# Attention on one Trainium2 core: one key-pair addition per step instead of four, its product a step later, and two releases for the probability buffers

## What was changed

The pair addition of a step is one GpSimd operation over all four heads (128x2048), after the step's last exponential. Its product with ones is a unit of its own, U, which stands third in a step and belongs to the step two before; V keeps parts 0 and 1, which move to the places of the old parts 1 and 2. `pv_done` now counts part 1 and a new semaphore `sums_done` counts U; ScalarE waits for `pv_done` and for the pair addition of two steps before, GpSimd for `sums_done` of two steps before. The six-piece chain on VectorE moves one maximum later, apart from the last piece.

```diff
         scores_done, exp_done, pair_done = sem("scores_done"), sem("exp_done"), sem("pair_summed")
         max_scored, max_done = sem("max_scored"), sem("max_done")
         e_ready, x_turned, xt_copied = sem("minus_max_ready"), sem("minus_max_turned"), sem("max_rows_copied")
-        pv_done, o_summed, o_taken, sums_taken = sem("pv_done"), sem("o_summed"), sem("o_taken"), sem("sums_taken")
+        pv_done, sums_done, o_taken, sums_taken = sem("pv_done"), sem("sums_done"), sem("o_taken"), sem("sums_taken")
         some_ready, rec_ready = sem("reciprocal_ready"), sem("reciprocal_rows_ready")
         on_ready, oh_ready, ol_ready = sem("o_norm_ready"), sem("o_hi_ready"), sem("o_lo_ready")
         o_stored = [sem(f"o_stored{i}") for i in range(2)]
...
 
         AHEAD = 26
         OWN = MU - AHEAD
-        STEP = "SMVSMVSMSVM"
+        STEP = "SMUSMVSMSVM"
         TURN_OWN, TURN_NEXT = 2, 6
 
         def units(step):
 
 
-            count, out = {"S": 0, "M": 0, "V": 0}, []
+            count, out = {"S": 0, "M": 0, "V": 0, "U": 0}, []
             for kind in STEP:
                 i = count[kind]
                 count[kind] += 1
...
                         out.append(("Y", 1))
                     if i == 1 and step == TURN_NEXT:
                         out.append(("X", 0))
+                elif kind == "U":
+                    out.append(("U", step - 2))
                 else:
                     out.append(("V", (step - 1, i)))
             return out
 
         FULL = [u for s in range(STEPS) for u in units(s)]
-        RINGED = [u for u in FULL if u[0] != "V"]
+        RINGED = [u for u in FULL if u[0] not in "UV"]
         PREPARE = [("M", i) for i in range(MU // 2)] + [("X", 0)] + [("M", i) for i in range(MU // 2, AHEAD)]
         FROM = -len(PREPARE) % RING
         assert len(RINGED) % RING == 0 and OWN <= GH * TURN_OWN and OWN + MU // 2 <= GH * TURN_NEXT
...
                     for h in range(GH):
                         last = nc.tensor.matmul(oacc[h * DK:(h + 1) * DK], v[buf][:, kt, h * DK:(h + 1) * DK], prob[:, s % 2, h, part],
                                                 tile_position=(0, h * DK), start=(kt == 0), stop=(kt == KT - 1))
-                    if kt == KT - 1:
-                        last.then_inc(o_summed, 1)
-                else:
-                    pe.wait_ge(pair_done, SU * t + GH * (s + 1))
-                    if kp == 0:
-                        pe.wait_ge(sums_taken, 2 * t + hf)
-                    for h in range(GH):
-                        last = nc.tensor.matmul(dacc[h * DK:(h + 1) * DK], k.ones[:], pair[:, s % 2, h],
-                                                tile_position=(0, h * DK), start=(kp == 0), stop=(kp == KP - 1))
-                    last.then_inc(pv_done, 1)
+                    if part == 1:
+                        last.then_inc(pv_done, 1)
+
+            def sums_of(s, t):
+
+                hf, kp = divmod(s, KP)
+                pe.wait_ge(pair_done, STEPS * t + s + 1)
+                if kp == 0:
+                    pe.wait_ge(sums_taken, 2 * t + hf)
+                for h in range(GH):
+                    last = nc.tensor.matmul(dacc[h * DK:(h + 1) * DK], k.ones[:], pair[:, s % 2, h],
+                                            tile_position=(0, h * DK), start=(kp == 0), stop=(kp == KP - 1))
+                last.then_inc(sums_done, 1)
 
             def body(t, u, buf, first, prepare):
                 at = 0
...
                             product(s, part, t, buf)
                         elif not first:
                             product(STEPS - 1, part, t - 1, (buf - 1) % NB)
+                        continue
+                    if kind == "U":
+                        if i >= 0:
+                            sums_of(i, t)
+                        elif not first:
+                            sums_of(STEPS + i, t - 1)
                         continue
                     if kind in "MX" and not prepare:
                         continue
...
 
 
             pe.sem_inc(pv_done, STEPS + 2)
+            pe.sem_inc(sums_done, STEPS + 2)
             pe.sem_inc(scores_done, 2 * SU)
 
             pe.wait_ge(k.group0_loaded, 16 * STACK_LOADS)
...
                     turn((n + FROM) % RING, i, 0)
             pe.wait_ge(loaded[0], 16 * LOADS)
             steps(pe, body)
-            for part in range(3):
+            sums_of(STEPS - 2, GROUPS - 1)
+            for part in range(2):
                 product(STEPS - 1, part, GROUPS - 1, (GROUPS - 1) % NB)
+            sums_of(STEPS - 1, GROUPS - 1)
             pe.wait_ge(exp_done, SU * (GROUPS + 1))
             out.tensor(nc, pe, k, banks, {6: (o_taken, 2 * GROUPS), 7: (sums_taken, 2 * GROUPS)})
 
         @block.gpsimd
         def _(pool):
             def body(t, u, buf, first, prepare):
-                for i in range(SU):
-                    s, h = divmod(i, GH)
-                    pool.wait_ge(exp_done, SU * (t + 1) + i + 1)
-                    nc.gpsimd.tensor_tensor(pair[:, s % 2, h], prob[:, s % 2, h, 0], prob[:, s % 2, h, 1], ALU.add).then_inc(pair_done, 1)
+                for s in range(STEPS):
+                    pool.wait_ge(exp_done, SU * (t + 1) + GH * (s + 1))
+                    pool.wait_ge(sums_done, STEPS * (t + 1) + s + 1)
+                    nc.gpsimd.tensor_tensor(pair[:, s % 2], prob[:, s % 2, :, 0], prob[:, s % 2, :, 1], ALU.add).then_inc(pair_done, 1)
 
             out.weight_maximum(nc, pool)
             for i in range(2):
...
 
                 n = 2 * t + hf
                 act.wait_ge(on_ready, n + 1)
-                act.wait_ge(o_summed, n + 1)
+                act.wait_ge(pv_done, STEPS + 2 + STEPS * t + (hf + 1) * KP)
                 nc.scalar.copy(osum[:], oacc[:]).then_inc(o_taken, 1)
 
             def high(hf, t):
...
             def body(t, u, buf, first, prepare):
                 at = 0
                 for kind, i in FULL:
-                    if kind == "V" or (kind in "MX" and not prepare):
+                    if kind in "UV" or (kind in "MX" and not prepare):
                         continue
                     slot = at % RING
                     at += 1
...
                         s, h = divmod(i, GH)
                         if h == 0:
                             act.wait_ge(pv_done, STEPS * (t + 1) + s + 1)
+                            if STEPS * t + s >= 2:
+                                act.wait_ge(pair_done, STEPS * t + s - 1)
                         if t == 2 and s < 2 and h == 1:
                             out.load_w(act, d, 0, s)
                         act.wait_ge(scores_done, SU * (t + 2) + i + 1)
...
 
             def sums_out(hf, t):
                 n = 2 * t + hf
-                dve.wait_ge(pv_done, STEPS + 2 + STEPS * t + (hf + 1) * KP)
+                dve.wait_ge(sums_done, STEPS + 2 + STEPS * t + (hf + 1) * KP)
                 nc.vector.transpose(sums[:].rearrange("p b j -> p (b j)"), dacc[:]).then_inc(sums_taken, 1)
 
             def invert(hf, t):
...
             def low_second(hf, t):
                 low(1, hf, t)
 
-            AFTER = {(1, 0): sums_out, (1, 2): invert, (2, 0): spread, (2, 2): normalize, (3, 1): low_first, (3, 3): low_second}
+            AFTER = {(1, 1): sums_out, (1, 3): invert, (2, 1): spread, (2, 3): normalize, (3, 2): low_first, (3, 3): low_second}
 
             def body(t, u, buf, first, prepare):
                 at = 0
...
                 for s in range(STEPS):
                     m = 0
                     for kind, i in units(s):
-                        if kind == "V":
+                        if kind in "UV":
                             continue
                         if kind in "MX" and not prepare:
                             m += kind == "M"
```

## The computation

```python
# x, ctx: (4, 1024, 512); Wq, Wk, Wv, Wo: (512, 512)
Q, K, V = proj(layernorm(x), Wq, bq), proj(ctx, Wk, bk), proj(ctx, Wv, bv)   # (4, 16, 1024, 32)
scores = einsum('bhqd,bhkd->bhqk', Q, K) / sqrt(32)
attn = softmax(where(mask == 0, -1e9, scores), axis=-1)
ctx2 = einsum('bhqk,bhkd->bhqd', attn, V)
x = x + tanh(g_xattn) * (merge_heads(ctx2) @ Wo.T + bo)
x = x + tanh(g_ffn) * ffn(layernorm(x))        # quantise, W1, gelu, quantise, W2
```

## Baseline

| What | Value |
|---|---|
| Time, median of 3 runs | 1515.57 us (1514.73 to 1516.78) |
| The profiled execution: its span | 1512.8 us |
| Busy in the span: TensorE, VectorE, GpSimd, ScalarE | 1399.2, 1262.4, 906.9, 898.5 us |
| Busy from 460 to 560 us, amid the attention: TensorE, VectorE, GpSimd, ScalarE | 99.39, 90.21, 82.14, 71.05 us |
| Pair additions on GpSimd, 128x512 f32 | 512, mean 1308 ns, 662.3 us |
| Maxima on VectorE, 128x1024 f32 | 512, mean 1215 ns, 610.2 us |
| Starts of the product with ones in consecutive steps | 500.24, 506.34, 512.87, 519.17, 525.42 us |
| Start of a step (its first scores), and of its first v product, third in the step | 507.63, 508.49 us |

### One profiled run, no edit

One profiled execution on the slowest core, in us unless ns is written; L12 is line 12 of the kernel. 1 busy time (PEld: TensorE's weight loads), 2 busy tenths in 40 slices (PEclk: granted clock), 3 DMA queues, 4 the chain that ended last, 5 costly groups with the idle time before them and its releaser, 6 DMA issues. The chain is left out here.

```text
span 1512.8 us, 34312 instructions
## 1 busy us (share of the span) xinstructions
PE 1399.2 (92%) x14598; PEld 578.3 (38%) x14598; DVE 1262.4 (83%) x1313; ACT 898.5 (59%) x1050; POOL 906.9 (60%) x697
## 2 busy tenths in 40 slices
PE   5999999779999999999999999999989869974997
PEld 2444444323333333333333343333334334431443
DVE  5877777588898989898989898989738889998886
ACT  4333233147777777767777767777764878763453
POOL 6421111068888888888888888888865579900100
PEclk9999999999999999999999999999999979996999
DMA  9665565761253123312331233120028526545885
GB/s 306 203 217 185 173 204 170 188 168 41 57 144 86 45 60 89 85 51 54 89 86 49 55 89 85 43 62 19 16 89 292 197 111 269 232 167 195 291 307 208
DMA packets 126925, 207.11 MB, mean 137 GB/s; under 512 B 11956, under 2 KB 65204, under 8 KB 125248
## 3 DMA queue, kind: packets, MB, share of 16 engines
q1 hardware_dynamic: 117504, 186.68, 39.9%
q10 hardware_dynamic: 5856, 9.44, 1.9%
q0 software_dynamic: 3424, 8.95, 1.8%
HBM read 124.29 MB, written 72.35 MB: 130 GB/s over the span
## 5 line engine op out<-in xcount | busy, mean ns | idle before, releaser
L763 POOL TENSOR_TENSOR x<-x 128x512 f32<-128x512 f32 x512 | 662.3, 1308 | 137.3 <-ACT x L817 133.3
L852 DVE TENSOR_REDUCE row_max<-ring 128x1 f32<-128x1024 f32 x512 | 610.2, 1215 | 79.8 <-PE ring L662 76.7
L817 ACT ACTIVATE x<-ring 128x1024 f32<-128x1024 f32 x512 | 513.9, 1024 | 227.6 <-PE ring L724 226.0
L686 PE MATMUL o_acc<-x,v 128*32 128x512 f32 x2048 | 264.6, 592 | 3.2 <-ACT x L817 2.3
L724 PE MATMUL ring<-ffn_w_int 128*32 128x512 f16 x2560 | 194.7, 380 | 2.5 <-DVE row_max L852 0.3
L662 PE MATMUL ring<-ffn_w_int 128*32 128x512 f16 x2560 | 193.8, 379 | 0.5
L695 PE MATMUL sum_acc<-x,ones 128*32 128x512 f32 x1024 | 132.2, 592 | 1.4 <-POOL x L763 1.4
L662 PE MATMUL ring<-x 128*32 128x512 f16 x1536 | 118.9, 390 | 12.6 <-DVE row_max L852 8.4
L1474 PE MATMUL down<-ffn_w_int,hq 128*128 128x512 bf16 x512 | 115.1, 386 | 16.0 <-ACT hq L1460 16.0
L1262 PE MATMUL hid<-xqT,ffn_w_int 128*128 128x512 bf16 x512 | 118.5, 386 | 9.4 <-ACT xqT L1292 8.3
L724 PEld LDWEIGHTS ring<-ffn_w_int 128*32 128x32 f16 x2560 | 63.0, 96 | 152.7 <-DVE row_max L852 78.1
(11 more groups left out here) (208 smaller groups left out, 2058.6 us busy)
## 6 DMA issues: line engine op xcount, KB each, us to landing
scratch_G<-gelu SPq DMA_DIRECT2D x56, 512.0 KB, 2.6
g_in<-scratch_G SPq DMA_DIRECT2D x28, 1024.0 KB, 5.9
x<-in_ctxT SPq DMA_DIRECT2D x8, 1024.0 KB, 7.2
x<-in_x SPq DMA_DIRECT2D x8, 1024.0 KB, 8.9
v<-scratch_V SPq DMA_DIRECT2D x16, 512.0 KB, 7.8
scratch_V<-x SPq DMA_DIRECT2D x28, 256.0 KB, 3.1
out<-x POOLq DMA_DIRECT2D x7, 1024.0 KB, 7.5
ffn_w_int<-scratch_QH SPq DMA_DIRECT2D x20, 256.0 KB, 4.1
```

Of the source, the lines that this page charges most:

```text
L686: last = nc.tensor.matmul(oacc[h * DK:(h + 1) * DK], v[buf][:, kt, h * DK:(h + 1) * DK], prob[:, s % 2, h, part], tile_position=(0, h * DK ...
L763: nc.gpsimd.tensor_tensor(pair[:, s % 2, h], prob[:, s % 2, h, 0], prob[:, s % 2, h, 1], ALU.add).then_inc(pair_done, 1)
L817: nc.scalar.activation(prob[:, s % 2, h], ring[slot][:], ACT.Exp, scale=SM_SCALE).then_inc(exp_done, 1)
L852: nc.vector.tensor_reduce(mraw[:, i:i + 1], ring[slot][:], AX.XY, ALU.max).then_inc(max_done, 1)
```

## On the chip

The kernel now needs 12.7% more time.

The changed kernel takes 1707.18 us (median of 4 runs, 1705.88 to 1712.45) against 1516.17 us before in the same session: ratio 1.1268, 95% interval 1.1249 to 1.1287, 191 us slower. The profiled execution has a span of 1704.6 us.

The account below looks back on a forecast made before the run. TensorE and VectorE were taken to share the limit where the change acts. 64 waits of 2.7 us, 173 us, less some 15 us of today's waits gave 1515.6 + 158 = 1673 us, between 1560 and 1710.

Parts of the forecast that it names:

- fewer and cheaper GpSimd operations bring nothing by themselves: GpSimd: four additions of about 1.28 us become one of some 4.54 us; no gain, since GpSimd isn't the limit.
- The price of the long addition: GpSimd's one 128x2048 addition per step: some 4.54 us, as an addition of that shape takes elsewhere.
- VectorE waits until GpSimd's running operation ends: VectorE operations with both inputs in SBUF wait for GpSimd's running operation; with 4.54 us operations, up to 4.5 us.
- two of the three operations would meet the addition and the first low half would not: Normalisation and second low half, after a step's last maximum, wait about 3.1 us each; the first low half falls into the gap.
- The sum of the holds: Two waits per four steps, 32 times, each lengthening its step by about 2.7 us: 173 us.
- The other term: Some 15 us subtracted for the waits that VectorE already has in the kernel before.
- 64 x 2.7 = 173 us, less some 15 us: Whole-kernel sum of added waits less today's waits: 158 us on top of 1515.6 us.
- The way to the faster side: GpSimd lets VectorE in, or both operations meet the gap; earlier normalisation waits vanish too: about 1508 us; faster 0.12.

## Afterwards

### Why the prediction was right in its mechanism and 34 us short

The main cause: GpSimd's single addition of a step lasts 4.57 us, and two VectorE operations, the normalisation and the second low half of the output, are held behind it in 29 of the 32 halves (each of the 16 groups of heads is worked in two halves of four steps). With these moved to where GpSimd is idle, and all else of the change kept, the kernel took 1498.54 us instead of 1707.18; with the addition split into four operations at the same point it took 1560.39 us. The holds cost about 178 us; TensorE's clock, which fell behind many of the idle stretches that they made, cost about 31 us more, against 15 us by which the kernel without these holds is faster than the kernel before: 194 us in sum, for 194 us over the 1513.45 us that the kernel before took beside these runs and 191 us over its 1516.17 us beside the changed kernel.

- That fewer and cheaper GpSimd operations bring nothing by themselves was a fair reading of the changed kernel: GpSimd's total fell by 78 us and the time rose by 191. The price of the long addition, taken from one of the same shape elsewhere, was 4.54 us; it measured 4.57 us.
- That VectorE waits until GpSimd's running operation ends, however long it is, held. The normalisation issued at 553.43 ended 0.54 us after a 4.56 us addition that had begun at 552.15. The Trainium skill, "SBUF — State Buffer", section "SBUF: two separate sides", says that a VectorE operation with two SBUF inputs and a GpSimd operation that reads SBUF share one pair of ports, which the first to start keeps for its whole instruction. By that rule the trace agrees, down to the end of the wait.
- That two of the three operations would meet the addition and the first low half would not, each with a wait of about 3.1 us, came out: in the changed kernel the normalisation took 3.81 us against 0.68 us unheld, a second low half at 564.06 us 3.15 against 0.48 us (others up to 3.5 us), and the first one 0.47 us. The sum of the holds came out by luck in part. The forecast took 64 holds that lengthen a step by 2.7 us each, 173 us, as if some of the 3.1 us were absorbed. Nothing much was: with the clock kept at 1.00 by extra matmuls a half took 30.64 us, against 24.50 us without holds, which is 3.07 us for each hold. But the merged addition held 58 operations, two in each of 29 halves, and 58 x 3.07 = 178 us. A count that was too high and a price that was too low nearly cancelled. The other term, 15 us less for the shorter waits of the kernel before, equals the 15 us by which the kernel without the 58 holds is faster than the one before; that difference also holds whatever else the change is worth.
- The step that failed is the sum, "64 x 2.7 = 173 us, less some 15 us": it lacked a term for TensorE's clock and treated the idle stretches as idle only. Behind 35 of the 58 held operations (26 of 29 normalisations, 9 of 29 second low halves) the granted clock was 0.55 to 0.63 for almost 4 us, and eight matmuls took up to 1.08 us for 0.61 us. Halves averaged 31.75 us, against 30.64 us in the kernel with extra matmuls and the clock at 1.00, and 30.60 us in the one half of the changed kernel in which the clock never fell: 28 x 1.11 = 31 us of the 34 us that were missing. The sum then closes to within a few us: 1498.54 + 178 + 31 = 1708 us, for 1707.18 us measured. Filling the idle time with repeated matmuls made the kernel 22 to 25 us faster; the rest up to 31 us is about what the added work cost in the first group, three of whose filled steps have no hold: the first normalisation began at 369.6 us there, for 364.0 us in the changed kernel. The Trainium skill, "TensorE: Matmul & The Clock Gate", section "HAM oscillation — how this bites in real kernels", describes a loop whose waits throttle the clock again in every round. The trace agrees in part, with VectorE in the place of the DMA: the clock fell again and again, but behind 35 of 58 waits and not behind all.
- The way to the faster side was named, that the operations meet the gap, with about 1508 us. It isn't what the change does, but with the normalisation and the second low half moved the kernel took 1498.54 us, 15 us or 1.0% under the kernel before, where the forecast had a gain of 8 us.

What stays open: how much of that 1.0% comes from the absence of the old, shorter holds (0.47 us on the normalisation, 1.15 - 0.68, and 0.61 us on a first low half, 1.09 - 0.48) and how much from the merged addition and the later sums. The old holds come to 1.2 us in a half (0.12 us on a second low half with them), more than the 25.17 - 24.50 = 0.67 us by which a half got shorter. So they could account for all of the gain, and that the merged addition gains anything by itself isn't shown. The kernel before with its three operations in a gap wasn't tried. Its additions are spread over the step and leave only 0.2 to 0.7 us between them around 510 us.

### What to carry to other kernels

When operations of GpSimd are merged, ask first which VectorE operations with two SBUF inputs run beside them, and at what phase: the hold grew here with the length of the single GpSimd operation (3.1 us behind one of 4.57 us, 1.1 us behind four of about 1.35 us each) and not with GpSimd's total, which was larger with four (657.8 for 584.5 us). Where TensorE is nearly full, a microsecond of hold was nearly a microsecond lost (6.14 us for 6.18 us of holds), and one that leaves TensorE idle, as for 2.09 and 2.76 us here, is to be priced with the slower matmuls behind it as well. The merged addition does no harm once the few VectorE operations concerned stand where GpSimd is idle: the same change was worth -15 us or +191 us by the place of two small operations.

### What the runs showed of the hardware

- The hold works in both directions. With the pieces in the gap, the addition that started at 561.08, while the 0.68 us normalisation from 560.63 still ran, took 4.68 us, and the one at 567.11, which overlapped the two low halves by 0.42 us, took 4.86 us; undisturbed ones took 4.56 us.
- Not every VectorE operation is held: maxima, which read PSUM, kept 1.21 us in all kernels, and the stream transposes from one SBUF tile to another, with one input, took 0.70 us. With the pieces in the gap, one ran from 558.52 to 559.22 us, all of it beside the addition from 554.66 to 559.22.
- The clock didn't fall after every idle stretch of the same length. In the changed kernel TensorE idled for 2.75 us ahead of 369.00, and the granted clock from 369 to 373 us was 1.00; after the 2.76 us ahead of 558.44 it was 0.55. So halves of one kernel range from 30.6 us, where the clock never fell, to 33.1 us, where it fell behind both holds.
- Extra matmuls of no use to the result, placed in time that was idle anyway, made the kernel 1.3% faster.
